# Shared expert of a mixture-of-experts layer: 704 inner rows in six blocks, the last with gate and up columns together

**Profile.** One profiled execution on the slowest core, in us unless ns is written; L12 is line 12 of the kernel. 1 busy time (PEld: TensorE's weight loads), 2 busy tenths in 40 slices (PEclk: granted clock), 3 DMA queues, 4 the chain that ended last, 5 costly groups with the idle time before them and its releaser, 6 DMA issues. The chain is left out here.

```text
span 2218.7 us, 43525 instructions
## 1 busy us (share of the span) xinstructions
PE 2135.4 (96%) x13185; PEld 1952.5 (88%) x13186; DVE 1452.6 (65%) x4594; ACT 1190.8 (54%) x3951; POOL 1353.1 (61%) x1942
## 2 busy tenths in 40 slices
PE   5899999999999999999999999798999999999997
PEld 3799999999999999999999999566999999889776
DVE  5688888888888888888888888564222222223665
ACT  2567667667667767767767767642323333223222
POOL 2697667667667677677667666325842027885760
PEclk9999999999999999999999999898999999999999
DMA  5600450000000000000000000126753235663561
GB/s 154 214 23 20 137 174 20 4 23 20 4 23 21 4 23 20 4 22 21 4 23 20 4 1 2 55 94 242 257 170 116 80 121 173 197 210 116 166 181 39
DMA packets 88027, 177.51 MB, mean 80 GB/s; under 512 B 11616, under 2 KB 40992, under 8 KB 87712
## 3 DMA queue, kind: packets, MB, share of 16 engines
q1 hardware_dynamic: 54224, 100.92, 14.6%
q10 hardware_dynamic: 23328, 40.73, 5.5%
q0 software_dynamic: 10288, 33.58, 4.7%
HBM read 108.06 MB, written 67.13 MB: 79 GB/s over the span
## 5 line engine op out<-in xcount | busy, mean ns | idle before, releaser
L962 PE MATMUL bank<-whi,xT_lo 128*128 128x384 f32 x1024 | 366.8, 358 | 4.3 <-PEq L181 3.2
L964 PE MATMUL bank<-whi,xT_hi 128*128 128x384 f32 x1024 | 345.3, 337 | 0.0
L963 PE MATMUL bank<-wlo,xT_hi 128*128 128x384 f32 x1024 | 345.1, 337 | 0.0
L811 POOL TENSOR_TENSOR cross<-nat,rope_tables 128x128 f32<-128x128 f32 x256 | 111.7, 436 | 364.2 <-DVE nat L660 364.1
L737 ACT COPY probT<-bank 128x128 f32<-128x128 f32 (+3 forms) x256 | 109.2, 427 | 302.5 <-PE bank L572 302.4
L1824 DVE TENSOR_TENSOR shlo<-bank,shhi 128x256 fp32r<-128x256 f32 x76 | 32.3, 425 | 290.3 <-ACT shhi L1747 290.3
L962 PE MATMUL bank<-ring_hi,xslo 128*128 128x352 f32 x600 | 202.2, 337 | 10.4 <-issue 9.0
L673 DVE SCALAR_TENSOR_TENSOR prob<-taken,prob 128x32 f32<-128x32 f32 (+15 forms) x256 | 205.5, 803 | 0.9 <-ACT prob L748 0.8
L962 PEld LDWEIGHTS bank<-whi,xT_lo 128*128 128x128 f32 x1024 | 193.4, 189 | 5.0 <-issue 3.5
L964 PE MATMUL bank<-ring_hi,xshi 128*128 128x352 f32 x600 | 195.5, 326 | 0.0
L963 PE MATMUL bank<-ring_lo,xshi 128*128 128x352 f32 x600 | 195.2, 325 | 0.0
(11 more groups left out here) (284 smaller groups left out, 6373.2 us busy)
## 6 DMA issues: line engine op xcount, KB each, us to landing
staged<-in_wexp SPq DMA_DIRECT2D x80, 544.0 KB, 4.1
slots_in<-zeros SPq DMA_DIRECT2D x41, 512.0 KB, 6.5
xslot<-slots_in ACTq DMA_DIRECT2D x76, 256.0 KB, 2.8
slots_out<-yslot ACTq DMA_DIRECT2D x76, 256.0 KB, 2.2
wraw<-in_wh SPq DMA_DIRECT2D x16, 768.0 KB, 4.3
slots_out<-zeros SPq DMA_DIRECT2D x9, 512.0 KB, 6.4
acc<-in_x SPq DMA_DIRECT2D x4, 1024.0 KB, 12.0
wo<-in_Wo SPq DMA_DIRECT2D x16, 256.0 KB, 2.6
```

Source lines behind the costliest of these rows:

```text
L811: pool.tensor_tensor(cross[:, :, :], nat[:, a.two, :, 0:2 * ROT], sin, ALU.mult).then_inc(s_mult, 1)
L962: pe.matmul(out, wl_, xh_, start=first, stop=False)
L963: pe.matmul(out, wh_, xl_, start=False, stop=False)
L964: return pe.matmul(out, wh_, xh_, start=False, stop=last)
```

**Old kernel.**

| what | value |
| --- | --- |
| time, median of 3 runs | 2219.73 us (2218.08 to 2222.73) |
| span of the profiled execution | 2218.7 us |
| TensorE busy | 2135.4 us, 96% of the span |
| VectorE, ScalarE, GpSimd busy | 65%, 54%, 61% |
| routed experts begin, and shared expert of the last three chunks begins | about 1523 us, about 2055 us |
| TensorE busy in each 20 us window from 2060 to 2200 us | 20.00 us, granted clock 1.00 |
| TensorE idle, windows 1900 to 2000 us | 9.0 us |
| longest wait of TensorE within 2010 to 2219 us | 1.2 us, once |
| weight loads `staged` <- wexp | 80 of 544 KB, median 4.1 us from issue to landing |
| packets of all DMA queues | 88027, 177.51 MB |

**Computes.**

```python
h = jax.nn.silu(jnp.einsum('td,edh->teh', xf, w1)) * jnp.einsum('td,edh->teh', xf, w3)
y = jnp.einsum('teh,ehd,te->td', h, w2, cw)
z = jax.nn.silu(xf @ sw1) * (xf @ sw3) @ sw2     # sw1, sw3: 512 x 704; sw2: 704 x 512
return (y + z).reshape(b, s, d)
```

**Modification.** The 704 inner rows of the shared expert are cut into five blocks of 128 and one of 64. In the last block the 64 gate columns and the 64 up columns lie side by side in one stationary operand of 128 columns, so gate comes out in partitions 0 to 63 of the bank and up in partitions 64 to 127. ScalarE copies the upper half down to partitions 0 to 63 (in the late stage it waits for the low part of the block before it first), then takes silu of the lower half. The down product of the last block contracts over 96 rows, of which 32 are zeros. The weights lie in the two ring slots in units of 512 columns in the order of use, and their loads gather runs of at most 128 columns (512 bytes) from the layout in memory, which stays; the quarters are of 1024, 1024, 1152 and 1152 columns, for every expert. The first block of the shared expert waits for four quarters as before, later ones for five, six and eight.

```diff
+QUARTER_AT = (0, 1024, 2048, 3200, WCOLS)
+
+
 def quarter(q):
-    return slice(q * WCOLS // QUARTERS, (q + 1) * WCOLS // QUARTERS)
+    return slice(QUARTER_AT[q], QUARTER_AT[q + 1])
+
+
+SH = NSH * INTER
+SHB = (SH + P - 1) // P
+SH_TAIL = SH - (SHB - 1) * P
+UNIT = KC * P
+SHARED_UNITS = [(0, 0), (0, 1), (0, 2), (1, 0), (1, 1), (1, 2), (2, 2), (2, 0), (2, 1), (3, 0), (3, 1), (3, 2),
+                (4, 0), (4, 1), (4, 2), (5, 0), (5, 2)]
+SHARED_PIECES = {0: QUARTERS, 2: QUARTERS + 1, 3: QUARTERS + 2, 4: 2 * QUARTERS}
+
+
+def shared_cols(b, kind, k=0):
+
+    at = SHARED_UNITS.index((b, kind)) * UNIT + k * P
+    return at // WCOLS, slice(at % WCOLS, at % WCOLS + (UNIT if kind == 2 else P))
+
+
+def shared_rows(b, down):
+
+    return P if b < SHB - 1 else 3 * P // 4 if down else SH_TAIL
+
+
+def expert_runs(first, count, step):
+
+    at = first
+    while at < first + count:
+        e, r = divmod(at, INTER)
+        size = min(first + count - at, INTER - r, step - r % step)
+        yield e, r, at - first, size
+        at += size
+
+
+def shared_loads(wexp, staged, slot, q):
+
+    moves = []
+    lo_, hi_ = (slot * WCOLS + x for x in (QUARTER_AT[q], QUARTER_AT[q + 1]))
+    for u, (b, kind) in enumerate(SHARED_UNITS):
+        first, last = max(lo_, u * UNIT), min(hi_, (u + 1) * UNIT)
+        if first >= last:
+            continue
+        dst = staged[:, first - slot * WCOLS:last - slot * WCOLS]
+        if kind == 2:
+            cols = slice(first - u * UNIT, last - u * UNIT)
+            rows = P if b < SHB - 1 else SH_TAIL
+            for e, r, at, size in expert_runs(b * P, rows, P):
+                w2 = wexp[E + e, r % P:r % P + size, w2_cols(r // P)[0]:w2_cols(r // P)[1]]
+                moves.append((dst[at:at + size, :], w2[:, cols]))
+            for i in range((P - rows) // 32):
+                blank = wexp[E + i, INTER % P:P, w2_cols(HB - 1)[0]:w2_cols(HB - 1)[1]]
+                moves.append((dst[rows + 32 * i:rows + 32 * i + 32, :], blank[:, cols]))
+            continue
+        ks = slice((first - u * UNIT) // P, (last - u * UNIT) // P)
+        by_k = dst.rearrange("p (k i) -> p k i", i=P)
+        parts = [(kind, b * P, P, 0)] if b < SHB - 1 else [(0, b * P, SH_TAIL, 0), (1, b * P, SH_TAIL, SH_TAIL)]
+        for w, inner, count, to in parts:
+            for e, r, at, size in expert_runs(inner, count, INTER):
+                src = wexp[E + e, :, w * KC * INTER:(w + 1) * KC * INTER].rearrange("p (k i) -> p k i", k=KC)
+                moves.append((by_k[:, :, to + at:to + at + size], src[:, ks, r:r + size]))
+    return moves
...
-    NB = NSH * HB
+    NB = SHB
...
+            elif m % NB == NB - 1:
+                eng.tensor_tensor(hid[0:rows, :], gate[0:rows, :], up3[0:rows, :], ALU.mult).then_inc(s_hid_dve, 1)
...
-                    sp.dma_start(staged[:, quarter(q)], t["wexp"][e, :, quarter(q)]).then_inc(s_piece[q], 16)
+                    if i < 2 * QUARTERS:
+                        for dst, src in shared_loads(t["wexp"], staged, i // QUARTERS, q):
+                            sp.dma_start(dst, src).then_inc(s_piece[q], 16)
+                    else:
+                        sp.dma_start(staged[:, quarter(q)], t["wexp"][e, :, quarter(q)]).then_inc(s_piece[q], 16)
...
                 def up(c, q):
                     m = c * NB + q
-                    s, b = divmod(q, HB)
-                    rows = hb_rows(b)
-                    if c == 0 and b == 0:
-                        pe.wait_ge(s_wlo, (s + 1) * QUARTERS)
+                    last = q == NB - 1
+                    if c == 0 and q in SHARED_PIECES:
+                        pe.wait_ge(s_wlo, SHARED_PIECES[q])
                     if m:
                         pe.wait_ge(s_silu, m)
                     else:
                         pe.wait_ge(s_lgc, NCH)
-                    for w, dst, done in ((0, b_u1, s_u1), (1, b_u3, s_u3)):
+                    for w, dst, done in ((0, b_u1, s_u1), (1, b_u3, s_u3))[0:1 if last else 2]:
                         if w:
                             wait_hid(pe, m - 1)
                         for k in range(KC):
                             if q == 0 and w == 0:
                                 pe.wait_ge(s_xlo, c * KC + k + 1)
-                            at = w13_cols(w, k)[0] + b * P
-                            mm = three_products(pe, dst[0:rows, :],
-                                                (whi[:, seq_slot(s), at:at + rows], wlo[:, seq_slot(s), at:at + rows]),
+                            s, cols = shared_cols(q, w, k)
+                            mm = three_products(pe, dst[:, :], (whi[:, seq_slot(s), cols], wlo[:, seq_slot(s), cols]),
                                                 (xhi[:, k, :], xlo[:, k, :]), k == 0, k == KC - 1)
                         mm.then_inc(done, 1)
...
                         rows = rows_of(m)
                         wait_hid(act, m - 1)
                         act.wait_ge(s_u1, m + 1)
+                        if q == NB - 1:
+                            act.copy(up3[0:rows, :], b_u1[P - rows:P, :])
                         act.activation(gate[0:rows, :], b_u1[0:rows, :], ACT.Silu).then_inc(s_silu, 1)
...
                 def late_up(c, q):
                     m = c * NB + q
-                    s, b = divmod(q, HB)
-                    rows = hb_rows(b)
-                    if c == 0 and b == 0:
-                        pe.wait_ge(s_w, (E + s + 1) * QUARTERS)
+                    last = q == NB - 1
+                    if c == 0 and q in SHARED_PIECES:
+                        pe.wait_ge(s_w, E * QUARTERS + SHARED_PIECES[q])
                     wait_for(pe, c_silu, m)
-                    for w, dst, done in ((0, b_u1, c_u1), (1, b_u3, c_u3)):
+                    for w, dst, done in ((0, b_u1, c_u1), (1, b_u3, c_u3))[0:1 if last else 2]:
                         if w:
                             wait_for(pe, c_hid, m)
                         for k in range(KC):
                             if q == 0 and w == 0:
                                 pe.wait_ge(c_xlo, c * KC + k + 1)
-                            at = w13_cols(w, k)[0] + b * P
-                            mm = three_products(pe, dst[0:rows, :],
-                                                (whi[:, slot(s), at:at + rows], wlo[:, slot(s), at:at + rows]),
+                            s, cols = shared_cols(q, w, k)
+                            mm = three_products(pe, dst[:, :], (whi[:, slot(s), cols], wlo[:, slot(s), cols]),
                                                 (cxhi[:, k, :], cxlo[:, k, :]), k == 0, k == KC - 1)
                         mm.then_inc(done, 1)
...
                     wait_for(act, c_hid, m - 1)
                     act.wait_ge(c_u1, m + 1)
+                    if q == NB - 1:
+                        act.wait_ge(c_hlo, m)
+                        act.copy(chid[0:rows, :], b_u1[P - rows:P, :])
                     act.activation(cgate[m % 2][0:rows, :], b_u1[0:rows, :], ACT.Silu).then_inc(c_silu, 1)
...
                     dve.wait_ge(c_silu, m + 1)
-                    dve.wait_ge(c_u3, m + 1)
                     wait_for(dve, c_hlo, m)
-                    dve.tensor_tensor(chid[0:rows, :], cgate[m % 2][0:rows, :], b_u3[0:rows, :],
+                    if q == NB - 1:
+                        up = chid
+                    else:
+                        dve.wait_ge(c_u3, c * (NB - 1) + q + 1)
+                        up = b_u3
+                    dve.tensor_tensor(chid[0:rows, :], cgate[m % 2][0:rows, :], up[0:rows, :],
                                       ALU.mult).then_inc(c_hid, 1)
                     if more:
                         late_x_low(c + 1, 0)
```

More of the change, by code:

```diff
@@ L959, in three_products, with shared_count @@
+def shared_count(wexp, staged, slot, q):
+    return len(shared_loads(wexp, staged, slot, q))
 def three_products(pe, out, hi_lo_w, hi_lo_x, first, last):
@@ L1063, in wait_hlo, with rows_of, loaded @@
                 eng.wait_ge(s_hlo_dve, m - POOL_BLOCKS + 1)
-        def rows_of(m):
-            return hb_rows(m % HB)
+        def rows_of(m, down=False):
+            return shared_rows(m % NB, down)
+        def loaded(slot, q):
+            return 16 * sum(shared_count(t["wexp"], staged, s, q) for s in range(slot + 1))
         def hidden(eng, m):
@@ L1079, in hidden_low @@
         def hidden_low(eng, m):
-            rows = rows_of(m)
+            rows = rows_of(m, True)
             wait_hid(eng, m)
@@ L1167, in down @@
                     m = c * NB + q
-                    s, b = divmod(q, HB)
-                    rows = hb_rows(b)
-                    lo_, hi_ = w2_cols(b)
+                    s, w2 = shared_cols(q, 2)
+                    rows = rows_of(m, True)
                     wait_hlo(pe, m)
@@ L1176, in down @@
                         mm = three_products(pe, b_y[i][:, :], (hhi[0:rows, m % 2, cols], hlo[0:rows, m % 2, cols]),
```

(27 more changed lines are left out.)

**Outcome.** Change in run time: -0.4%.

The changed kernel takes 2211.13 us (median of 5 runs, 2209.33 to 2212.74) against 2219.73 us (5 runs, 2218.08 to 2222.73): ratio 0.996, 95% interval 0.9948 to 0.9971, or 8.6 us. The profiled executions are 2218.7 and 2210.9 us long, 7.8 us apart.

A forecast was written before the change was run, and what follows sets the result against it. TensorE was taken to bound both touched stages, until 2187.93 us. Chunk gains of 2.0, 2.4, 2.8 and 1.2 us make 8.4, less 1.0 for loads: 7.4 us, 2212.3 us, range 2208.0 to 2218.5 us.

The forecast's parts named there:

- The price of the removed matmuls: Last block's second pass of 12 matmuls, 0.23 us each: 2.8 us less TensorE time per chunk, 11.2 us in four chunks.
- The pace of the matmuls that stay: Remaining gate and up matmuls on TensorE: no term for a changed pace; one matmul put at 0.23 us.
- The first chunk: End of first chunk: 3.7 us from copy to low part behind only 12 matmuls (2.8 us); gain of 2.0 us.
- The loads in runs of 512 bytes: Weight loads, first piece awaited by ScalarE in a loop with TensorE busy: cost of 1.0 us; later loads have slack.
- The first late chunk: Chunk ending near 2098 us: eight transposes more as cover, but VectorE's low part only at 2101.4; gain of 2.4 us.
- The second late chunk: Chunk after the one ending near 2098 us: full gain of the removed matmuls, 2.8 us.
- The last chunk: End of kernel, set by VectorE from 2192.35 us: 3.7 us behind the last up matmul, not 2.1; gain of 1.2 us.

**Why the prediction came out as it did.**

The prediction was 2212.3 us, with a range of 2208.0 to 2218.5 us; measured were 2211.13 us. The main cause is the one that it names, the second pass of matmuls that is gone: with the last block's 64 gate and 64 up columns put through TensorE in two passes again, in the otherwise changed kernel, the time was 2218.25 us, ratio 0.9994 to the kernel before, while the changed kernel has 0.996. The 48 matmuls less of TensorE, which sets the time there, bring some 7.5 of the 8.6 us, with some 3.4 us of doubt to either side by the two intervals. Of the steps of the sum, though, several missed, and that they made up for each other is luck.

**The price of the removed matmuls** was 12 x 0.23 = 2.8 us in each of four chunks, 11.2 us. That held: 0.695 us for three (a triple), 2.78 us for twelve.

**The pace of the matmuls that stay** was taken as unchanged. It was not: the triples of gate and up went from 0.696 to 0.681 us, which for the 44 triples of a chunk is some 0.64 us, 1.9 us for the three late chunks. In the first chunk more than half of it (24 of the 44 triples, 0.35 us) was lost in a wait of TensorE for silu of the third block, which both kernels end at the same time (1485.93 and 1485.94 us), because ScalarE waits for a load first. The 0.64 us and the matmuls that are gone make up the 3.41 us that the first late chunk gained before any wait. When the gate and up matmuls read their stationary operands at the old offsets (and so other weights), all else equal, the triples took 0.696 us again; when they began 128 bytes past the new places, 0.698 us. The new layout puts every stationary operand of gate and up at a multiple of 128 columns (512 bytes) of the ring, where the old one had a distance of 352 columns. This gain came with the layout, not with the merge, and the prediction had no term for it.

**The first chunk** was to gain 2.0 us, less 1.0 for the loads. It gained 1.68. The row of copy, silu, product, high and low part did not fit behind 12 matmuls, as forecast, but TensorE waited 1.46 us for it where the prediction had held back 0.8. From the 3.41 us of a chunk, 1.46 and the pace lost in the wait for silu (0.35) leave 1.6.

**The loads in runs of 512 bytes** were to cost 1.0 us. They cost nothing that shows: ScalarE split the first piece at 1434.05 us in place of 1434.38, having waited 0.50 us for it in place of 0.74, and queue 1 was busy for 14.9% of the span in place of 14.6%. The step that failed is the jump from more packets to a later first piece.

**The first late chunk** was to gain 2.4 us and gained 1.7 (from -1.63 to -3.35 us). The prediction looked at the down product, which needs the block's low part. It passed over the two token transposes in front of it, which wait for the low part of the first tokens, and VectorE makes that behind the block's product, which in turn stood behind two sums. TensorE idled 1.52 us there. With one of these sums moved behind the block the wait was gone (pairs of transposes 3.62 us apart, 5.30 in the changed kernel), and the kernel took 2208.62 us, ratio 0.9949 to the kernel before against 0.996 (the two intervals overlap, so the time alone does not show it; the gap that is gone does).

**The second late chunk** was to gain 2.8 us and gained 3.1, the pace included. **The last chunk** was to gain 1.2 us and gained 1.4 to the end of the span (from -6.43 to -7.8). Half of the mechanism was right: VectorE sets the end, and reaches its last sums only behind the whole row of five operations, 3.3 us. What the prediction passed over is that ScalarE was normalising a finished tile when the merged block was done, so that the row began some 1.1 us late (an estimate: in the other late chunks the copy started 0.5 us behind the start of the block's last matmul, here 1.6). The sums so came some 4.4 us behind the end of the block, where 3.7 was forecast. The quicker pace (some 0.6 us) and 0.5 us less behind the first of these sums made up for it. This is read from the trace; no run moved the normalisation.

The sum, 7.4 us, was so close to the measured 8.6 by luck: the pace (up to 2.6 us left out) and the loads (1.0 us too much) stood against waits taken too small. By the profile's spans 5.8 of 13.6 us did not arrive, where the prediction held back 2.8 us beside the loads.

The Trainium skill, "TensorE: Matmul & The Clock Gate", section "Back-to-back issue gap", says that in a stream of weight loads and matmuls both operations set the spacing. The traces agree in this much: matmuls of 512 columns started 0.227 to 0.233 us apart at a granted clock of 1.00, with a weight load of 188 ns before each, and the place that a weight load reads from moved the spacing. The sustained 131 ns that the section gives for 512 columns is far below what these float32r matmuls took, and here the measured spacing decides.

**What to carry to other kernels.**

Where TensorE is the limit, fill the stationary operand: 64 gate and 64 up columns went through in one pass of 12 matmuls, in place of two. The price is that what was hidden behind the second pass (silu) now stands in a row behind the first, so count what other matmuls are there to cover it, and look at every instruction of TensorE in that stretch, the transposes too, and at what the other engines do just before: two sums on VectorE cost 1.5 us here, and a normalisation of 0.82 us on ScalarE stood before the row in the last chunk. When a layout changes, compare the distance of matmul starts in both traces before crediting the gain to the instructions that are gone.

**What the runs showed of the hardware that was not expected.**

The column at which a float32r stationary operand of 128 x 128 begins in its tile changes the pace of the stream, though each weight load is recorded with the same 188 ns. With all starts at multiples of 512 bytes from the tile's start, three matmuls of 512 columns took 0.681 us; with all starts but one 128 bytes further 0.698; with starts 352 columns apart, 0.696. In the last case one start in four is at such a multiple too, and its triples took 0.69 us on average, so a single well-placed operand among others did not bring the quick pace. The granted clock was 1.00 in all of these. Which multiple is needed, and which part of the read is slower, was not tried.

The width counts too. At the old offsets it did not show: blocks of 96 columns had weight loads of 162 ns, and their triples took 0.69 to 0.70 us like those of 128. But where the last block went through in two passes of 64 columns, its gate operands began at the same multiples of 512 bytes as those of the other blocks, and their triples took 0.69 us and not 0.681, although the weight load was only 134 ns:

```profile
2091.51 0.40 PE L1035 MATMUL bank<-ring_hi,ring_lo 128*64 128x512 f32 x1
...
2092.20 0.39 PE L1035 MATMUL bank<-ring_hi,ring_lo 128*64 128x512 f32 x1
...
2092.89 0.40 PE L1035 MATMUL bank<-ring_hi,ring_lo 128*64 128x512 f32 x1
```

So a start at a multiple went with the quick pace only where the operand had all 128 columns. Why stays open.

By the Trainium skill, "TensorE: Matmul & The Clock Gate", section "LDWEIGHTS (loading the stationary operand)", the load lasts in proportion to the columns, at 1.2 columns per ns, which for 128 gives an estimate of 107 ns. The traces agree that it depends on the columns (64, 96 and 128: 134, 162 and 188 ns) and not on the rows (96 rows of 128 columns: 188 ns), and the steps of 28 and 26 ns for 32 columns are close to the section's rate. But each recorded duration is some 80 ns longer than the section's figure, so it is not in proportion, and here the measured duration decides.
